# Sharing out the expert sums of a pipelined four-layer network: what moves from VectorE to ScalarE and GpSimd

## The chip, the cores and the metric

The kernel runs on one core of one Trainium2 chip. The metric is the device time of one execution in microseconds (us); the median of several runs is compared. PE is TensorE, DVE VectorE, ACT ScalarE, POOL GpSimd, and SP is SyncE, which issues all DMAs here.

## The reference

32 sequences of 256 tokens with 128 channels pass through four layers, each followed by a residual sum and a layer norm:

- A: attention with 16 heads of 8 channels and a bias that falls with distance (values `v` have a bias; the output projection has one too);
- B: a mixture of 8 experts, two chosen for each token, plus one shared expert; each expert is `silu(x W1) * (x W3) W2`;
- C: attention over shifted copies of the sequence, with a gate;
- D: a second mixture of 8 experts, two chosen for each token, each expert one 128x128 matrix:

```python
logits = xf @ gate_w.T
w, sel = jax.lax.top_k(logits, TOP_K)
w = jax.nn.softmax(w, axis=1)
w_full = w_full.at[jnp.arange(n)[:, None], sel].add(w)
expert_out = jnp.einsum('nc,edc->ned', xf, expert_w)
out = jnp.einsum('ne,ned->nd', w_full, expert_out)
```

`w_full` is zero for the experts that were not chosen; the kernel computes all eight and weighs them.

## The kernel before, in words

One sequence is one element `e`; 256 tokens are two tiles (`TT` = 2) of 128. The layers are cut into stages, and `LAG` (line 40) says how many passes after an element's first stage each stage runs. Pass `t` runs stage A1 on element t, the score maxima S on t-1, A2 and A3 on t-2, B on t-3, B2 and C1 on t-4, Cs and C2 on t-5, D on t-6, and its norm D2 on t-7. So 39 passes are issued; from pass 7 to pass 31 all stages are present. `ORDER` (line 48) writes by hand the order of the steps on each engine within a pass: `pe`, `act`, `dve`, `pool` and `sp`. An engine works through its list in order and waits on semaphores for what a step needs. Whoever stands behind a waiting step waits too.

The parts that matter here:

- **A1.** PE computes q, k (A1.qk) and v (A1.v) of an element. ACT copies q and k to SBUF four times, in float32 and rounded to bf16 (A1.qk, lines 645 to 655). DVE subtracts the rounded part (A1.rest, line 897), ACT rounds the rest (A1.mid), DVE subtracts again (A1.lo, line 908). SP stores the three bf16 parts (A1.part.0 to .2, line 324) and loads them back as rows (A1.rows), from which S and ST are computed one and two passes later. DVE adds the bias to v while copying it from PSUM into `Vz` (A1.v, line 902).
- **S.** For each of 16 heads PE computes scores into one of two banks (S.s.k), and DVE takes the row maximum (S.max.k, line 1021). S.s.k waits for S.max.(k-2).
- **A2.** PE computes the transposed scores (A2.ST.k) into one of three banks, ACT takes the exp (A2.exp.k, line 698), and PE multiplies by `Vz` (A2.PV). The three banks are shared in turn by ST, D.y, B.ab and B.y; `take` (line 382) makes PE wait until the last user of a bank has read it.
- **B.** PE computes two products per expert (B.ab.n), ACT the silu (L708), DVE the product (B.wu.n, L1031), PE the second matrix (B.y.n, two experts to a bank), DVE the weighted sum (B.acc.n, L974).
- **C.** POOL multiplies keys and queries (C1.prod, L1093), PE sums (C1.sc); the softmax over shifts is Cs (Cs.mx, Cs.exp, Cs.sum, Cs.wT); SP stores the weights (Cs.dw) and loads them spread out (Cs.wb, C2.wb), 1 MB each; DVE multiplies them with values (C2.pv, L917), POOL adds them up (C2.add, L1085), DVE applies the gate (C2.gt, L1002), PE projects (C2.out, L443).
- **D.** PE multiplies the tokens with two experts at a time into a bank (D.y.n, n = 0 to 3). DVE then takes 4 steps for each n (D.acc.n, lines 942 to 957): expert by expert and tile by tile, bank times weight plus the running sum in `nD["y"]`. The first step starts from `x3` and must wait until ACT has normalised the element before out of the same `nD["y"]` (D2.nm, line 739, `actND`). D2.mom takes mean and variance of the sum.
- **Norms.** N.root.0 to .3 compute the inverse roots of all four norms of a pass on DVE; ACT then applies them (A3n.nm, C2n.nm, B2.nm, D2.nm, line 739).

At the start, SP loads the first constants, among them `bv0`, the bias of v, broadcast to all partitions by two DMAs (line 297), and PE, ACT and DVE wait for all of them. ACT's functions need two tables, one for exp and one for silu and tanh, so there are two table loads in a pass.

## Time and profile before

| what | value |
|---|---|
| runs | 1558.98, 1559.63, 1560.1 us, median 1559.63 |
| profiled execution | 1561.28 us; its span, first to last instruction, 1559.5 us |
| busy in the span | PE 1392.1 (89%), DVE 1319.1 (85%), ACT 843.3 (54%), POOL 660.3 (42%) |
| mean granted TensorE clock | 0.970 of full speed |
| moved by DMA | 145.90 MB, 94 GB/s in the mean |

A matmul's end is modelled: its length is longer than the distance to the next one, so two score matmuls of 0.27 and 0.22 us follow each other at 0.11 and 0.06. For PE the starts are to be read. An instruction row says: start, length, engine, line, operation, output and inputs, how many of them were merged, and in brackets the idle time of the engine before it and what ended it.

### The profile page before, as it was taken

Reading aid. Unit: us, or ns where it says so; the run is one execution under the profiler, and the core shown is the slowest. Engines: PE = TensorE matmul, PEld = TensorE weight load, DVE = VectorE, ACT = ScalarE, POOL = GpSimd, SP = SyncE. Lnnn points to the kernel's source line nnn. Section 1 sums busy time; section 2 is a strip of 40 time slices with the busy share of each in tenths; the row PEclk is TensorE's granted clock in tenths of the full one; section 3 lists DMA queues with packets and bytes.
Section 4 is the critical chain, followed back from the end, with each engine's and each line's share of the span. In section 5 each row is a group of like instructions: output and inputs, shape, how many; then the busy total and the mean of one; then the engine's idle time right before and its main releaser. Section 6 shows DMA issues by size and latency. Waiting matters only on the chain.

```text
span 1559.5 us, 34559 instructions
## 1 busy us (share of the span) xinstructions
PE 1392.1 (89%) x11872; PEld 1081.4 (69%) x11872; DVE 1319.1 (85%) x4159; ACT 843.3 (54%) x1806; POOL 660.3 (42%) x484
## 2 busy tenths in 40 slices
...
DMA packets 77931, 145.90 MB, mean 94 GB/s; under 512 B 8747, under 2 KB 64299, under 8 KB 64683
## 3 DMA queue, kind: packets, MB, share of 16 engines
...
## 4 chain that ended last, share of the span: by engine, by line
DVE 39%; PE 38%; issue 10%; DMA 4%; ACT 4%; POOL 1%; DVEq 0%; ACTq 0%; POOLq 0%; SPq 0%
DVE prod L917 8%; PE bPV L495 7%; DVE nBy L974 7%; PE bTU L479 6%; DVE mneg L1021 5%; DVE h L1031 5%; DVE nDy L955 5%; PE bS L538 4%; DMA prod<-d_w 3%; PE bTU L481 3%; PE bTU L550 2%; PE b L419 2%; PE bTU L551 2%; PE bS L541 2%; PE b L436 2%
## 5 line engine op out<-in xcount | busy, mean ns | idle before, releaser
L1085 POOL TENSOR_TENSOR prod<-prod 128x1024 f32<-128x1024 f32 (+2 forms) x160 | 290.0, 1813 | 205.7 <-DVE prod L917 198.1
L1093 POOL TENSOR_TENSOR prod<-kC,qC 128x512 f32<-128x512 f32 x256 | 322.3, 1295 | 125.7 <-ACT kC L672 125.7
L1021 DVE TENSOR_REDUCE mneg<-bS 128x2 bf16<-128x512 f32 x512 | 346.5, 693 | 32.8 <-PE bS L541 32.7
L708 ACT ACTIVATE sil<-bTU,b 128x256 f32<-128x256 f32 x288 | 136.7, 475 | 306.0 <-PE bTU L551 302.9
L698 ACT ACTIVATE P<-bTU 128x512 f32<-128x512 f32 x512 | 279.3, 603 | 11.8 <-PE bTU L481 11.4
L538 PE MATMUL bS<-stack 96*128 96x256 bf16 x1024 | 222.7, 279 | 52.3 <-DVE mneg L1021 46.1
L479 PE MATMUL bTU<-stack 97*128 97x256 bf16 x1024 | 209.8, 276 | 0.4 <-DMA stack<-mT 0.2
L541 PE MATMUL bS<-dist,identh 128*128 128x128 f16 x1024 | 198.9, 222 | 0.0
L917 DVE TENSOR_TENSOR prod<-prod,vC 128x512 f32<-128x512 f32 x256 | 185.0, 776 | 15.1 <-DMA prod<-d_w 15.1
L481 PE MATMUL bTU<-dist,identh 128*128 128x128 f16 x1024 | 192.0, 221 | 0.0
L550 PE MATMUL bTU<-x1T,w 128*128 128x256 f32 x576 | 175.9, 387 | 6.0 <-DVE h L1031 6.0
L538 PEld LDWEIGHTS bS<-stack 96*128 96x128 bf16 x1024 | 101.3, 99 | 109.4 <-DVE mneg L1021 78.2
L551 PE MATMUL bTU<-x1T,w 128*128 128x256 f32 x576 | 171.3, 379 | 0.0
L1099 POOL TENSOR_TENSOR x2b<-x,boc 128x256 f32<-128x256 f32 x32 | 24.5, 764 | 338.9 <-ACT x L739 338.9
L1031 DVE SCALAR_TENSOR_TENSOR h<-bTU,b,sil 128x256 f32<-128x256 f32 x288 | 134.6, 468 | 9.2 <-ACT sil L708 9.1
L521 PE MATMUL bTU<-w,h 128*128 128x128 f32 x1024 | 138.2, 283 | 2.3
L495 PE MATMUL bPV<-P,Vz 128*32 128x256 f32 x2048 | 137.9, 387 | 0.0
L464 PE MATMUL bTU<-ew,x3T 128*128 128x256 f32 x512 | 136.4, 393 | 0.0
L521 PEld LDWEIGHTS bTU<-w,h 128*128 128x128 f32 x1024 | 124.2, 191 | 14.8 <-DVE h L1031 7.5
L479 PEld LDWEIGHTS bTU<-stack 97*128 97x128 bf16 x1024 | 103.5, 101 | 38.6 <-ACT P L698 25.6
L955 DVE SCALAR_TENSOR_TENSOR nDy<-bTU,gc,nDy 128x128 f32<-128x128 f32 x448 | 126.5, 345 | 0.8 <-PE bTU L464 0.8
L974 DVE SCALAR_TENSOR_TENSOR nBy<-bTU,gc,nBy 128x128 f32<-128x128 f32 x448 | 123.9, 343 | 0.0
...
## 6 DMA issues: line engine op xcount, KB each, us to landing
...
```

The costliest lines, as they stand in the source:

```text
L479: mm(o[:, q], stack[e % 3][0:ROW_M + 1, 1, h, kt * 128:kt * 128 + 128], stack[e % 3][0:ROW_M + 1, 0, h, :], start=True, stop=False)
L481: i = mm(o[:, c], identh[:], dist[:], start=False, stop=True)
L495: i = mm(bPV[32 * j:32 * j + 32, half * T:half * T + T], Vz[e % 3][:, kt, 4 * j + rr, :], P[(4 * rr + j) % 8][:, kt, :], start=(rr == 0 an ...
L521: i = mm(o[:, c:c + 128], h9[:, x, tt * 128:tt * 128 + 128], w2[:, expert(x), :], start=True, stop=True)
L538: mm(o[:, qt * T:qt * T + T], stack[e % 3][0:ROW_M, 0, h, qt * 128:qt * 128 + 128], stack[e % 3][0:ROW_M, 1, h, :], start=True, stop=False)
L541: i = mm(o[:, c], identh[:], dist[:], start=False, stop=True)
L698: act_f(P[k % 8][:].rearrange("p a b -> p (a b)"), bTU[turn_bank("ST", k)][:], ACT.Exp, scale=SLOPES[head(k)]).then_inc(actA2.done("exp", ...
L917: v.tensor_tensor(pv[e % 2][:, 2 * p:2 * p + 2, :], wb[e % 2][:, 2 * p:2 * p + 2, :], shifted(vC[e % 2], p), ALU.mult).then_inc(dveC2.done ...
L974: v.scalar_tensor_tensor(nB["y"][:, tt, :], o[:, c:c + 128], gc[:, 0, tt, x:x + 1], x1[:, tt, :] if x == 0 else nB["y"][:, tt, :], ALU.mul ...
L1021: v.tensor_reduce(mneg[:, :, k], bS[k % 2][:].rearrange("p (a b) -> p a b", a=TT), op=ALU.max, axis=AX.X, negate=True).then_inc(dveS.done( ...
L1085: tt_(pv[e % 2][:, to:to + rows_, :], pv[e % 2][:, to:to + rows_, :], pv[e % 2][:, frm:frm + rows_, :], ALU.add).then_inc(poolSum.done("ad ...
L1093: tt_(prod[e % 2][:, 2 * p:2 * p + 2, :], shifted(kC, p), qC[:].unsqueeze(1).to_broadcast([128, 2, T]), ALU.mult).then_inc(poolC1.done("pr ...
```

## The change

In words: of the eight products of D, the even experts 2, 4 and 6 (n = 1, 2, 3) are scaled by ACT out of PSUM into `yD` (step D.ev.n); DVE adds the odd one of the pair on top (D.acc.n, now two steps for n > 0, four for n = 0), so that `yD` holds four partial sums; POOL adds these four up in two instructions (D.sum). A1.rest and A1.lo move from DVE to POOL. A1.v becomes a plain copy by ACT; the bias of v is instead multiplied once with the output matrix (one PE matmul, one DVE addition in pass 2) and added to the output's bias. All five orders are written anew.

```diff
 ORDER = {
     "pe": """
-        A1.qk A1.v S.s.0 S.s.1 A2.ST.0 A2.ST.1 A2.ST.2 S.s.2 A2.ST.3 A2.ST.4 Cs.scT A2.ST.5 S.s.3 A2.ST.6 A2.PV.0
-        B.xT A2.ST.7 A2.ST.8 A2.ST.9 D.xT S.s.4 S.s.5 B.lg D.lg A2.ST.10 A2.ST.11 Cs.wT A2.PV.1 C1.xT S.s.6 A2.ST.12
-        C1.qk A2.ST.13 A2.ST.14 A2.PV.2 A2.ST.15 B.cT S.s.7 D.y.0 B.ab.0 D.y.1 S.s.8 S.s.9 A2.PV.3 S.s.10 B.ab.1
-        B.ab.2 C1.vg S.s.11 B.ab.3 S.s.12 S.s.13 A3.pT B.ab.4 D.y.2 B.ab.5 S.s.14 C1.sc A3.aT D.y.3 B.ab.6 S.s.15
-        B.y.0 A3.out B.ab.7 B.ab.8 B.y.1 B.y.2 M.mT B.y.3 B.z C2.out""",
+        A1.qk A1.v S.s.0 S.s.1 A2.ST.0 A2.ST.1 A2.ST.2 S.s.2 Cs.scT A2.ST.3 A2.ST.4 A2.ST.5 A2.ST.6 A2.PV.0 A2.ST.7
+        A2.ST.8 S.s.3 A2.PV.1 B.xT A2.ST.9 S.s.4 D.xT Cs.wT A2.ST.10 S.s.5 B.lg D.lg C1.xT A2.ST.11 A2.ST.12 C1.qk
+        S.s.6 S.s.7 D.y.0 A2.PV.2 B.cT A2.ST.13 S.s.8 A2.ST.14 S.s.9 A2.ST.15 S.s.10 D.y.1 D.y.2 C1.vg B.ab.0 S.s.11
+        S.s.12 B.ab.1 A2.PV.3 S.s.13 B.ab.2 B.ab.3 A3.pT B.ab.4 B.y.0 S.s.14 C1.sc S.s.15 A3.aT B.ab.5 B.ab.6 B.y.1
+        A3.out B.ab.7 B.ab.8 M.mT B.y.2 D.y.3 B.y.3 B.z C2.out""",
     "act": """
-        A1.qk A2.exp.0 A2.exp.1 A2.exp.2 A2.exp.3 A2.exp.4 A2.exp.5 A3n.nm A2.exp.6 C2n.nm B.xT Cs.exp D.xT A2.exp.7
-        A2.exp.8 B2.nm A2.exp.9 A1.mid Cs.wT A2.exp.10 C1.xT G.ge A2.exp.11 A2.exp.12 C1.qk A2.exp.13 A2.exp.14 B.cT
-        A2.exp.15 D2.nm B.ab.0 B.ab.1 A3.cp B.ab.2 C1.vg B.ab.3 B.ab.4 B.ab.5 A3.aT C1.sc B.ab.6 B.ab.7 B.ab.8 M.mT""",
+        A1.qk A1.v A2.exp.0 A2.exp.1 A2.exp.2 A2.exp.3 A2.exp.4 Cs.exp A2.exp.5 A2.exp.6 A2.exp.7 A1.mid A3n.nm
+        C2n.nm B.xT B2.nm D.xT A2.exp.8 Cs.wT A2.exp.9 C1.xT A2.exp.10 G.ge A2.exp.11 C1.qk A2.exp.12 D2.nm
+        A2.exp.13 B.cT A2.exp.14 A2.exp.15 D.ev.1 D.ev.2 B.ab.0 B.ab.1 C1.vg A3.cp B.ab.2 B.ab.3 B.ab.4 B.ab.5
+        B.ab.6 A3.aT C1.sc B.ab.7 B.ab.8 M.mT D.ev.3""",
     "dve": """
-        B2.res D2.mom A1.rest S.max.0 N.root.0 A1.v N.root.1 S.max.1 N.root.2 N.root.3 Cs.mx S.max.2 S.max.3 Cs.sum
-        S.max.4 G.rank S.max.5 G.weigh A1.lo S.max.6 D.acc.0 S.max.7 S.max.8 D.acc.1 B.wu.0 S.max.9 S.max.10 C2.pv.0
-        B.wu.1 S.max.11 B.wu.2 C2.pv.1 C2.pv.2 C2.pv.3 B.wu.3 S.max.12 A3.rec B.wu.4 D.acc.2 A3.num C2.pv.4 C2.pv.5
-        C2.pv.6 C2.pv.7 S.max.13 B.wu.5 D.acc.3 B.wu.6 S.max.14 B.acc.0 S.max.15 B.wu.7 A3.res B.wu.8 B.acc.1
-        B.acc.2 C2.gt B.acc.3 C2.res""",
+        S.max.0 B2.res D2.mom Cs.mx N.root.0 N.root.1 S.max.1 N.root.2 S.max.2 N.root.3 Cs.sum S.max.3 S.max.4
+        S.max.5 G.rank G.weigh S.max.6 S.max.7 D.acc.0 S.max.8 S.max.9 D.acc.1 S.max.10 D.acc.2 S.max.11 C2.pv.0
+        S.max.12 B.wu.0 B.wu.1 C2.pv.1 C2.pv.2 C2.pv.3 B.wu.2 B.wu.3 A3.rec S.max.13 A3.num B.wu.4 B.acc.0 C2.pv.4
+        C2.pv.5 C2.pv.6 C2.pv.7 S.max.14 B.wu.5 S.max.15 B.wu.6 B.acc.1 A3.res B.wu.7 B.wu.8 B.acc.2 D.acc.3 C2.gt
+        B.acc.3 C2.res""",
     "pool": """
-        A3.xbo C2.xb C1.prod.0 C1.prod.1 C1.prod.2 C1.prod.3 C1.prod.4 C1.prod.5 C1.prod.6 C1.prod.7 C2.add.0
-        C2.add.1 C2.add.2 C2.add.3 C2.add.4""",
+        A1.rest C2.xb A1.lo C1.prod.0 C1.prod.1 C1.prod.2 C1.prod.3 C1.prod.4 C1.prod.5 C1.prod.6 C1.prod.7 C2.add.0
+        A3.xbo C2.add.1 C2.add.2 C2.add.3 C2.add.4 D.sum""",
     "sp": """
-        A3.x Cs.dw A1.part.0 Cs.wb A1.part.1 C2.wb X.xT A1.part.2 A1.rows.0 A1.rows.1 A1.rows.2 M.m D2.out""",
+        Cs.dw Cs.wb C2.wb A3.x A1.part.0 X.xT A1.part.1 A1.part.2 A1.rows.0 A1.rows.1 A1.rows.2 M.m D2.out""",
...
+        yD = sb("yD", [128, E // 2, TT, 128])
...
-            for tt in range(TT):
-                sp.dma_start(bv0[:, tt, :], bass.AP(A["bv0"].tensor, 0, [[0, 128], [1, 128]])).then_inc(ld_first, 16)
...
+                        if k == 0 and e == 0:
+                            pe.wait_ge(ld_const, 16 * N_CONST)
+                            mm(bPV[:, 0:128], bv0[:], wo0[:], start=True, stop=True).then_inc(setup_pe, 1)
...
+                    if what == "A1.v" and (e := r["A1"]) is not None:
+                        act.wait_ge(peA1.sem, peA1.count(e, "v"))
+                        act.wait_ge(pePV.sem, pePV.count(e - 3, "PV", 3))
...
+                        o = bass.AP(Vz[e % 3], 0, [[TT * H * 32, 128], [64, TT * H // 2], [40, 2], [1, HD]])
+                        nc.scalar.copy(o, b7[:, 0:T].rearrange("p (a r d) -> p a r d", r=2,
+                                                               d=HD)).then_inc(actA1v.done("v"), 1)
...
+                    if what == "D.ev" and (e := r["D"]) is not None:
+
+                        act.wait_ge(peD.sem, peD.count(e, "y", n))
+                        if n == 1:
+                            act.wait_ge(dveG.sem, dveG.count(t - LAG["G"], "c"))
+                            act.wait_ge(poolD.sem, poolD.count(e - 1, "all"))
+                        o = bTU[turn_bank("Dy", n)]
+                        for tt in range(TT):
+                            act_f(yD[:, n, tt, :], o[:, tt * T:tt * T + 128], ACT.Identity,
+                                  scale=gc[:, 1, tt, 2 * n:2 * n + 1]).then_inc(actE.done("ev", 2 * n - 2 + tt), 1)
...
+                        o = bTU[turn_bank("Dy", n)]
                         if n == 0:
                             dve.wait_ge(dveG.sem, dveG.count(t - LAG["G"], "c"))
                             dve.wait_ge(actNC.sem, actNC.count(e, "nm", 1))
-                            dve.wait_ge(actND.sem, actND.count(e - 1, "nm", 1))
-                        o = bTU[turn_bank("Dy", n)]
-                        for i in range(4):
-                            x, tt = 2 * n + i // 2, i % 2
-                            if x > 0:
-                                dve.wait_ge(dveD.sem, dveD.count(e, "acc", 4 * n + i - 2))
-                            c = tt * T + i // 2 * 128
-                            v.scalar_tensor_tensor(nD["y"][:, tt, :], o[:, c:c + 128], gc[:, 1, tt, x:x + 1],
-                                                   x3[:, tt, :] if x == 0 else nD["y"][:, tt, :], ALU.mult,
-                                                   ALU.add).then_inc(dveD.done("acc", 4 * n + i), 1)
+                            dve.wait_ge(poolD.sem, poolD.count(e - 1, "all"))
+                            for tt in range(TT):
+                                v.scalar_tensor_tensor(yD[:, 0, tt, :], o[:, tt * T:tt * T + 128], gc[:, 1, tt, 0:1],
+                                                       x3[:, tt, :], ALU.mult, ALU.add).then_inc(dveD.done("acc", tt), 1)
+                        for tt in range(TT):
+                            if n == 0:
+                                dve.wait_ge(dveD.sem, dveD.count(e, "acc", tt))
+                            elif tt == 0:
+                                dve.wait_ge(actE.sem, actE.count(e, "ev", 2 * n - 1))
+                            v.scalar_tensor_tensor(yD[:, n, tt, :], o[:, tt * T + 128:tt * T + 256],
+                                                   gc[:, 1, tt, 2 * n + 1:2 * n + 2], yD[:, n, tt, :], ALU.mult,
+                                                   ALU.add).then_inc(dveD.done("acc", 2 * n + 2 + tt), 1)
                     if what == "D2.mom" and (e := r["D2"]) is not None:
-                        dve.wait_ge(dveD.sem, dveD.count(e, "acc", 15))
+                        dve.wait_ge(poolD.sem, poolD.count(e, "all"))
                         moments(dveDn, e, nD)
...
+                        if k == 0 and r["A2"] == 0:
+                            dve.wait_ge(setup_pe, 1)
+                            v.tensor_tensor(bo0[:], bo0[:], bPV[:, 0:128].unsqueeze(1).to_broadcast([128, TT, 128]),
+                                            ALU.add).then_inc(setup_dve, 1)
...
+                    if what == "A1.rest" and (e := r["A1"]) is not None:
+                        pool.wait_ge(actA1.sem, actA1.count(e, "hi", 1))
+                        tt_(rest[:], qk[:], parts[:, :, 0, :], ALU.subtract).then_inc(poolA1.done("rest"), 1)
+                    if what == "A1.lo" and (e := r["A1"]) is not None:
+                        pool.wait_ge(st_part[2], dma_count(e - 1))
+                        pool.wait_ge(actMid.sem, actMid.count(e, "mid"))
+                        tt_(parts[:, :, 2, :], rest[:], parts[:, :, 1, :], ALU.subtract).then_inc(poolA1.done("lo"), 1)
+                    if what == "D.sum" and (e := r["D"]) is not None:
+
+                        pool.wait_ge(dveD.sem, dveD.count(e, "acc", 9))
+                        tt_(yD[:, 0:2], yD[:, 0:2], yD[:, 2:4], ALU.add).then_inc(poolD.done("half"), 1)
+                        pool.wait_ge(poolD.sem, poolD.count(e, "half"))
+                        pool.wait_ge(actND.sem, actND.count(e - 1, "nm", 1))
+                        tt_(nD["y"][:], yD[:, 0], yD[:, 1], ALU.add).then_inc(poolD.done("all"), 1)
```

ACT's setup in pass 1 ends, as before, with a wait for all of DVE's setup steps; these now include the addition of the folded bias, which DVE does in pass 2.

## Rows read from the trace of the kernel before

**Rows 1.** Busy time in one pass; columns: stretch, length, PE, PEld, DVE, ACT, POOL, PE clock, DMA share, GB/s.
```profile
666.07:710.35 44.28, 42.39 (x373) 33.23 (x372) 40.08 (x128) 26.07 (x56) 20.58 (x15) 1.00 0.38 99
```

**Rows 2.** Table of waits, whole span: who waited for whom, us in total, times, longest.
```profile
DVE nDy L955 <- ACT xout L739: 87.3, 29, 4.4
...
PE bS L538 <- DVE mneg L1021: 46.1, 71, 2.3
PE b L443 <- DVE gat L1002: 41.7, 32, 20.0
```

**Rows 3.** Timeline of DVE in one pass: D.acc.0, C2.pv.0, C2.gt, the next D.acc.0.
```profile
641.47 0.61 DVE L955 SCALAR_TENSOR_TENSOR nDy<-bTU,gc,x 128x128 f32<-128x128 f32 x2 [2.93 <-ACT xout L739]
...
646.36 1.06 DVE L917 TENSOR_TENSOR prod<-prod,vC 128x512 f32<-128x512 f32 x1
...
664.99 0.41 DVE L1002 SCALAR_TENSOR_TENSOR gat<-tg,prod 128x256 f32<-128x256 f32 x1
...
685.75 0.61 DVE L955 SCALAR_TENSOR_TENSOR nDy<-bTU,gc,x 128x128 f32<-128x128 f32 x2 [2.93 <-ACT xout L739]
```

**Rows 4.** Timeline of PE: C2.out, A1.qk, A2.ST.0, A2.ST.1, S.s.2, A2.ST.3.
```profile
665.55 0.68 PE L443 MATMUL b<-woc,gat 128*128 128x128 f32 x4 [0.44 <-DVE gat L1002]
666.07 0.60 PE L401 MATMUL b<-xT,wqk 128*128 128x256 f32 x2
...
668.06 0.27 PE L479 MATMUL bTU<-stack 97*128 97x256 bf16 x1
...
668.40 0.27 PE L479 MATMUL bTU<-stack 97*128 97x256 bf16 x1
...
670.40 0.28 PE L538 MATMUL bS<-stack 96*128 96x256 bf16 x1 [1.16 <-DVE mneg L1021]
...
670.85 0.28 PE L479 MATMUL bTU<-stack 97*128 97x256 bf16 x1
```

**Rows 5.** Timeline of ACT: A1.qk's first copy, the first six exps.
```profile
667.14 0.56 ACT L647 ACTIVATE qk<-b,bqk,qs 128x256 f32<-128x256 f32 x1 [3.76 <-PE b L402]
...
670.20 3.07 ACT L698 ACTIVATE P<-bTU 128x512 f32<-128x512 f32 x6
```

**Rows 6.** Groups of instructions by shape: busy us, mean ns of one, idle before.
```profile
L1093 POOL TENSOR_TENSOR prod<-kC,qC 128x512 f32<-128x512 f32 x256 | 322.3, 1295 | 125.7 <-ACT kC L672 125.7
L1085 POOL TENSOR_TENSOR prod<-prod 128x1024 f32<-128x1024 f32 x96 | 226.2, 2356 | 200.6 <-DVE prod L917 198.1
...
L955 DVE SCALAR_TENSOR_TENSOR nDy<-bTU,gc,nDy 128x128 f32<-128x128 f32 x448 | 126.5, 345 | 0.8 <-PE bTU L464 0.8
...
L739 ACT ACTIVATE x<-nBy,n_b,n_r 128x128 f32<-128x128 f32 x64 | 28.2, 499 | 0.0
...
L1099 POOL TENSOR_TENSOR x2b<-x,boc 128x256 f32<-128x256 f32 x32 | 24.5, 764 | 338.9 <-ACT x L739 338.9
...
L897 DVE TENSOR_TENSOR qk<-qk,parts 128x512 f32<-128x512 f32 x32 | 21.3, 666 | 19.4 <-ACT parts L654 19.4
...
L663 ACT COPY x1T<-b 128x256 f32<-128x256 f32 x32 | 11.5, 358 | 0.5 <-PE b L419 0.2
```

**Rows 7.** Timelines while filling and draining: first matmul, pass 5, pass 33, pass 34.
```profile
8.93 1.22 PE L401 MATMUL b<-xT,wqk 128*128 128x256 f32 x2 [8.93 <-DMA bv<-in_bv]
...
159.72 1.66 DVE L917 TENSOR_TENSOR prod<-prod,vC 128x512 f32<-128x512 f32 x1 [2.89 <-DMA prod<-d_w]
...
1397.86 0.61 DVE L955 SCALAR_TENSOR_TENSOR nDy<-bTU,gc,x 128x128 f32<-128x128 f32 x2 [4.39 <-ACT xout L739]
...
1429.49 0.72 DVE L1050 TENSOR_REDUCE sC<-ds 128x32 f32<-128x544 f32 x1 [2.45 <-ACT ds L743]
```

**Rows 8.** Timeline of SP's DMA queue: the last row loads of an element, issued.
```profile
650.95 2.02 SPq L336 DMA_DIRECT2D stack<-d_parts  x3
```

**Rows 9.** Timeline of POOL: the eight products; the four last adds, after C2.pv.7.
```profile
638.49 10.06 POOL L1093 TENSOR_TENSOR prod<-kC,qC 128x512 f32<-128x512 f32 x8 [3.71 <-ACT kC L672]
...
656.59 6.95 POOL L1085 TENSOR_TENSOR prod<-prod 128x1024 f32<-128x1024 f32 x4 [3.03 <-DVE prod L917]
```

**Rows 10.** C2.pv's line: shortest, median and longest duration in ns.
```profile
L917 DVE TENSOR_TENSOR prod<-prod,vC x256: 675/689/2023, 159.7 to 1529.7; 128x512 f32<-128x512 f32 x128
```

57 lines of the change are left out of this document (25 added, 32 removed).

## The prediction, made before the changed kernel was run

> **What bounds the kernel now.** The kernel repeats one pass, so I first took the busy times of one whole pass [rows 1]. It lasts 44.28 us, with PE busy 42.39, DVE 40.08, ACT 26.07 and POOL 20.58. PE's clock is fully granted there (1.00). The reader should see two nearly full engines and two half empty ones. No order of the steps can bring a pass under PE's 42.39, so at most 1.89 us of it are to be had.
>
> Next, the table of waits [rows 2]. DVE's largest is for ACT's xout: 87.3 us in 29 waits, 3.0 each. PE's own are for a row maximum on DVE (46.1) and for C2.gt (41.7, most of it in the last passes).
>
> The timelines of one pass give the places. DVE stops 2.93 us before D.acc.0 and again one pass later, 685.75 - 641.47 = 44.28 [rows 3]: D.acc.0 overwrites nDy, which D2.nm still reads, and D2.nm stands late in ACT's order. PE then runs into what DVE owes it. It idles 0.44 before C2.out, which wants C2.gt, and 1.16 before S.s.2, which wants S.max.0 [rows 4]; S.max.0 stands behind B2.res, D2.mom and A1.rest. Count t from A1.qk at 666.07. A1.qk, A1.v and two S steps take 1.99, and a score step 0.34 (668.06 to 668.40) [rows 4]. Three ST steps therefore end at t = 3.01, and S.s.2 starts at 4.33: a stall of 1.32 (the shown idle is shorter, since the last matmul's tail counts as busy). ACT limits the same stretch: it begins A1.qk at t = 1.07 and, after four copies and a table load, the first exp at 4.13; six exps take 3.07, one each 0.49 if the last is 0.6 long [rows 5].
>
> **The change, part by part, per pass.** Times t in the new pass come from walking the new orders by hand, each engine's steps one after the other at the rows' durations. *DVE loses* six D.acc steps (345 ns), A1.rest (666), A1.lo (of the same size, taken alike) and A1.v (128x256, as long as C2.gt's 0.41 [rows 3]): 2.07 + 0.67 + 0.67 + 0.41 = 3.82 us [rows 6]. Of 44 us DVE is then idle for 44 - (40.08 - 3.82) = 7.7. By itself this is worth nothing until PE's waits shrink, since PE is the fuller engine.
>
> *DVE's wait* goes. D.acc.0 now writes yD and waits for D.sum of the pass before. D.sum starts with the end of D.acc.3, about 1 us before the next pass, and takes 2.2, so it ends near t = 1.1; D2.mom, the first to need it, comes behind S.max.0 and B2.res at t = 3.5. Queued behind D2.mom on DVE are Cs.mx and the roots, for which ACT's Cs.exp waits: 2.4 us of cover, beyond which each us is lost. What is late next is D.ev: D.acc.1 cannot start before ACT has scaled D.y.1. I put that wait near 2 us, on a DVE that has the time; behind it stand S.max.10, which PE needs 0.6 later, and on ACT, behind D.ev.2, the table load and the first silu.
>
> *ACT gains* six scalings and A1.v. A pair of 128x128 activations with pointers for scale and bias is 2 x 0.484 to 0.499 long and costs 0.87 overlapped; the copy of 128x256 costs 0.36 [rows 6]. Three pairs and the copy make 2.97, so ACT goes from 26.1 to 29 of 44: not the bound. But A1.v stands before the table load, on the path to the first exp. Bounds for its delay: 0.24 (overlapped with its neighbour) and 0.56 (the slowest of that size, A1.qk's [rows 5]); I take 0.30, nearest to a plain copy.
>
> *POOL gains* A1.rest and A1.lo (128x512, no such row with bf16 output; nearest 1.30, bounds 0.76 for half the size and 2.4 for twice) and D.sum, 1.30 + 0.76 [rows 6]. That is 4.7 us, POOL from 20.6 to 25.3. A1.rest starts when the copies end, t = 2.9, and A1.mid on ACT needs it only near 9. A1.lo now waits behind C2.xb, which waits for B2.nm, and lands near t = 14; before, it stood behind G.weigh on DVE, later than that, so nothing is late. Behind A1.lo on POOL stand the products, which wait for C1.qk near t = 16.7 anyway. On SP, A1.part.0 and A3.x are moved behind Cs.wb and C2.wb. All these transfers leave within some 6 us of each other in both orders, so I price the move at nothing. Its cover: the last row loads were issued by 652.97 [rows 8], and S.s.0, the first to use the rows, starts behind A1.qk and A1.v of the next pass, about 1.3 after 666.07 [rows 4], 14 us later. If that is gone, each us late is a us of the pass. C2.gt needs the four last adds, 6.95 after C2.pv.7 [rows 9]; they end about 0.5 before C2.gt's turn.
>
> *PE's new waits.* S.max.0 is now first on DVE, so the 1.32 goes. What is late next is the first exp: t = 4.43, and a bank is free 0.65 after an exp starts (670.20 to 670.85) [rows 4, 5], so 5.08. PE has 3.01 + 0.34 for S.s.2 + 0.45 for Cs.scT to do until then: stall about 1.25. ST.4 to ST.6 then follow exps at 0.49 against 0.34: 0.45, where the order before lost about 0.25. PV.1 and B.xT now sit right behind exp 7 and A3n.nm: 0.4, an estimate from the exp spacing. At the end C2.out still waits: from the end of D.y.3, D.ev.3 (0.2 + 0.87), D.acc.3 (0.6) and C2.gt (0.56 until C2.out, 664.99 to 665.55 [rows 3, 4]) make 2.2, against B.y.3 and B.z, 1.9: 0.3. Sum: 1.25 + 0.2 + 0.4 + 0.3 = 2.15. Removed: 1.32, C2.out's 0.44 with its tail 0.6, and some 0.5 of smaller waits for maxima (46.1 less 28 x 1.16, over 28 passes [rows 2]): 2.4. Gain 0.3 us per pass, between a loss of 0.1 (A1.v at 0.56 and few of the small waits saved) and 1.2; 27 full passes: 8 us.
>
> *Filling and draining.* PE's first matmul waits 8.93 us for the two broadcast loads of bv0 [rows 7]; without them about 3 less. POOL's slower subtractions give back 1.2 in the first pass, and ACT's setup now waits in pass 2 for the folded bias, which comes after that pass's first PE steps (1.99 [rows 4]) where ACT began at 1.07, and one DVE step: 1.8 with hops. The two cancel. In pass 5 C2.pv.0 waited 2.89 for its load [rows 7]; it now comes later: 2.9 saved. In the drain, D.acc.0's 4.39 wait falls where DVE is the bound (I take 3 of it), and Cs.mx moves ahead of the roots, so that the exp's 2.45 wait [rows 7] runs beside them (3.5 over three passes). At the very end D.sum is exposed: 1.30 + 0.76, a hop, and the last scaled pair: 2.7 lost. Together 6.7 saved.
>
> **The sum.** The profiled execution took 1561.28, its span 1559.5. 1561.28 - 8 - 6.7 = 1546.6; the median of the runs shown, 1559.63, lies 1.65 below the profiled one, so about 1545. I say 1544.
>
> **The rivals.**
> *Full relief (faster).* If the exp phase packs better than I walk it and the tail wait vanishes, a pass is 43.1: 1.2 x 27 + 6.7 = 39, so 1521. For it: DVE's 7.7 us of slack. Against it: the table load and A1.v are on ACT's path whatever DVE does.
>
> *Nothing (no change).* What S.s.2 and C2.out gain goes to the exp phase in full, and filling and draining gain 1 instead of 6.7: 1559. For it: PE is the fuller engine and not one matmul is removed.
>
> *The tail collides (slower).* D.sum starts on POOL the moment D.acc.3 is done, which is when C2.gt starts on DVE, and C2.gt reads two tensors from SBUF. C2.pv.0, of that kind, takes 1.06 [rows 3] where it starts under POOL's products (638.49 to 648.55 [rows 9]), against a median of 689 ns and a worst of 2023 [rows 10]. The same worst ratio, 2.9, on C2.gt's 0.41 is 0.8 more; if C2.gt waits out the whole first sum of 1.30, it is 1.3. All of it falls on C2.out, at the head of PE's next pass. It decides from 0.7 per pass up, where 27 x (0.7 - 0.3) eats the 6.7 and passes the measurement's bound. At 0.8 to 1.3: 27 x 0.5 to 27 x 1.0, less 6.7, or 1566 to 1580; 1572 in the middle. Against it: the overlap may be only 0.2 us, and the smaller collision (1.06 for 0.69) costs C2.gt just 0.2. The Trainium skill, "GPSIMD Engine Reference", section "8. Key points", says that GpSimd shares its SBUF interfaces with VectorE and that VectorE instructions with two SBUF inputs contend. By that rule, the trace agrees in C2.pv.0; the other operations that DVE keeps beside the new POOL work read PSUM and one tensor, and the rule leaves them alone.
>
> *Not what it says.* D.ev could need a table load between exps and silus. The same function runs between exps as the norms' scaling in the kernel before without one, so I give this no chance of its own.
>
> **How the numbers follow.** Forecast, 1533 to 1554: 0.45. Full relief, down to 1506: 0.22. Nothing, 1555 to 1563: 0.14. Collision, 1564 to 1585: 0.19. The range leaves out the lowest part of the second and the upper half of the last: 1513 to 1570. About 0.2% (3 us) can be told from no change: faster, below 1556.5, is 0.45 + 0.22 + 0.03 = 0.70; same is 0.11; slower, 0.19. The forecast's own range is 1533 to 1554.
>
> **What would show it.** Right: no wait of DVE for xout; a wait of D.acc.1 for D.ev near 2 us; PE's wait before S.s.2 gone and one of about 1.2 before ST.3 for exp; passes of 43.9 to 44.0; C2.gt near 0.41 to 0.6. Wrong: C2.gt above 1 us or passes above 44.3 (the collision); passes near 43 (full relief); S.s.0 waiting for the stack's loads, or DVE for D.sum, which I priced at nothing.

## The result, and the profile of the changed kernel

The changed kernel takes 1555.36 us (median of 20 runs, 1554.17 to 1560.6), the kernel before 1559.48 (20 runs). The ratio is 0.9979, 95% interval [0.9971, 0.9986]: 0.2% faster, where 1.0% was forecast. The profiled execution took 1558.27 us, its span 1556.5, against 1561.28 and 1559.5.

Three stretches say where the 3.0 us came from. They are cut at the starts of A1.qk, which PE's timeline gives for every pass.

| stretch | before | after | difference | forecast |
|---|---|---|---|---|
| start to pass 7 | 222.46 | 227.36 | +4.9 | -2.9 |
| passes 7 to 30 | 1064.27 | 1060.60 | -3.7 | -8 (for 27 passes) |
| pass 31 to the end | 272.7 | 268.5 | -4.2 | -3.8 |

A full pass is now 44.19 us long where it was 44.28; the rest of the 3.7 is two passes of the kernel before that were 45.00 long. Busy times of one whole pass, columns as in [rows 1]:

```profile
669.30:713.52 44.22, 42.55 (x374) 33.11 (x373) 38.33 (x119) 28.10 (x63) 24.53 (x20) 1.00 0.39 100
```

VectorE is busy 1.75 us less, not 3.82: steps that overlap count less here than their mean lengths, and one step became longer (below). The table of waits, as [rows 2]:

```profile
DVE yD L966 <- ACT yD L704: 67.8, 68, 3.0
...
PE bTU L483 <- ACT P L722: 35.7, 31, 2.9
...
PE b L444 <- DVE gat L1013: 32.0, 5, 19.8
```

VectorE no longer waits for xout; it waits for D.ev instead. PE hardly waits for the row maximum any more (2.5 in all, 46.1 before); it waits for the exp P. The timelines of the same pass, PE, then VectorE, ScalarE and GpSimd, answer to [rows 3, 4, 5, 9]:

```profile
672.32 0.27 PE L544 MATMUL bS<-stack 96*128 96x256 bf16 x1
...
672.65 0.60 PE L573 MATMUL b<-ident,scs 128*128 128x128 f32 x4
674.35 0.28 PE L483 MATMUL bTU<-stack 97*128 97x256 bf16 x1 [1.09 <-ACT P L722]
...
679.84 0.41 PE L420 MATMUL b<-ident,x 128*128 128x128 f32 x2 [0.30 <-ACT x L763]
...
699.87 1.16 PE L527 MATMUL bTU<-w,h 128*128 128x128 f32 x8 [0.15 <-DVE h L1046]
...
713.00 0.68 PE L444 MATMUL b<-woc,gat 128*128 128x128 f32 x4
```

```profile
691.68 0.61 DVE L966 SCALAR_TENSOR_TENSOR yD<-bTU,gc,yD 128x128 f32<-128x128 f32 x2 [1.63 <-ACT yD L704]
...
694.49 1.74 DVE L925 TENSOR_TENSOR prod<-prod,vC 128x512 f32<-128x512 f32 x1
...
699.34 0.86 DVE L1046 SCALAR_TENSOR_TENSOR h<-bTU,b,sil 128x256 f32<-128x256 f32 x2
...
712.42 0.43 DVE L1013 SCALAR_TENSOR_TENSOR gat<-tg,prod 128x256 f32<-128x256 f32 x1
```

```profile
672.00 0.39 ACT L668 COPY Vz<-b 128x256 f32<-128x256 f32 x1
672.40 1.28 ACT L722 ACT_TABLE_LOAD   x1
673.70 2.56 ACT L722 ACTIVATE P<-bTU 128x512 f32<-128x512 f32 x5
```

```profile
668.39 1.38 POOL L1099 TENSOR_TENSOR yD<-yD 128x512 f32<-128x512 f32 x1 [0.32 <-DVE yD L966]
...
672.20 1.16 POOL L1091 TENSOR_TENSOR qk<-qk,parts 128x512 f32<-128x512 f32 x1 [1.63 <-ACT parts L660]
...
686.05 9.63 POOL L1125 TENSOR_TENSOR prod<-kC,qC 128x512 f32<-128x512 f32 x8 [2.57 <-ACT kC L686]
```

S.s.2 starts at t = 672.32 - 669.30 = 3.02, 1.3 earlier than before, and ST.3 at 5.05, 0.27 later than before (4.78). The stall has changed its place. For PE's stalls I take the distance of two starts less the shortest that the two traces have for such a pair (for C2.out, which waits throughout before, the shortest behind a matmul of that kind), as a mean of 15 full passes. Before: S.s.2 1.32, other maxima 0.55, C2.out 0.60, the exps' pace 0.26. After: ST.3 1.25, the exps' pace 0.42, B.xT 0.37, C2.out 0.23, and two that the prediction does not have: 0.32 before B.y.0 (699.87) and 0.19 before A3.out.

C2.pv.0 is the line to remember. It takes 1.74 where the same instruction later takes 0.68. GpSimd's eight products end at 686.05 + 9.63 = 695.68, C2.pv.0 at 696.23. It stands ahead of B.wu.1 and B.wu.2, for which B.y.0 waits.

Filling, in PE's, ScalarE's and VectorE's timelines of pass 2, and in busy times of four stretches (columns as in [rows 1], PE's clock the third from the end):

```profile
45.30 0.28 PE L483 MATMUL bTU<-stack 97*128 97x256 bf16 x1 [2.89 <-ACT P L722]
```

```profile
41.33 0.56 ACT L653 ACTIVATE qk<-b,bqk,qs 128x256 f32<-128x256 f32 x1 [2.40 <-issue]
```

```profile
40.82 0.42 DVE L1031 TENSOR_TENSOR bo<-bo,bPV 128x256 f32<-128x256 f32 x1 [1.61 <-PE bPV L475]
```

```profile
42.00:46.80 4.80, 1.91 (x17) 1.02 (x17) 1.15 (x2) 4.77 (x10) 1.15 (x1) 1.00 0.93 325
46.90:50.20 3.30, 3.30 (x25) 1.50 (x24) 0.00 (x0) 1.31 (x3) 0.00 (x0) 0.50 0.10 34
...
63.95:70.70 6.75, 6.40 (x28) 5.07 (x29) 2.65 (x10) 2.38 (x7) 0.95 (x1) 0.50 0.08 22
...
101.55:141.18 39.63, 37.91 (x339) 28.88 (x338) 25.44 (x81) 23.41 (x50) 13.29 (x12) 0.96 0.14 46
```

ScalarE's setup waits for VectorE's addition of the folded bias, so its first copy of pass 2 comes at t = 41.33 - 36.09 = 5.24 (before: 3.20). PE idles 2.89 before ST.3, and at 46.8 its granted clock falls from 2.4 to 1.2 GHz, and again at 63.9. It falls once more at 108.3 in pass 4, for 3.4, after PE has idled there for the exps:

```profile
106.59 0.28 PE L483 MATMUL bTU<-stack 97*128 97x256 bf16 x1 [1.53 <-ACT P L722]
```

In the kernel before the clock stays at 1.00 from 41 us to the draining. Passes 2, 3 and 4 take 29.72, 35.74 and 39.63 us instead of 25.13, 33.78 and 37.38.

### The profile page after: what moved, and what is told of

It is laid out like the page before. It is cut to its first block, busy times and chain, and to the rows that moved or that the text cites. A ratio compares the mean times of both kernels' runs of the same rounds, so it can differ in the third digit from the quotient of the medians.

```text
span 1556.5 us, 34694 instructions
## 1 busy us (share of the span) xinstructions
PE 1400.7 (90%) x11874; PEld 1082.3 (70%) x11874; DVE 1261.4 (81%) x3872; ACT 908.7 (58%) x2030; POOL 788.9 (51%) x612
## 4 chain that ended last, share of the span: by engine, by line
PE 61%; DVE 13%; issue 11%; ACT 7%; DMA 4%; POOL 2%; SPq 2%; DVEq 0%; ACTq 0%; POOLq 0%
PE bTU L527 7%; PE bTU L483 7%; PE bTU L465 6%; DVE prod L925 6%; PE bS L544 4%; PE bTU L556 4%; PE bTU L557 4%; PE bPV L501 4%; PE b L565 3%; DMA prod<-d_w 3%; PE bTU L485 3%; DVE h L1046 2%; PE bS L547 2%; POOL prod L1117 2%; ACT x L763 2%
## 5 line engine op out<-in xcount | busy, mean ns | idle before, releaser
L1125 POOL TENSOR_TENSOR prod<-kC,qC 128x512 f32<-128x512 f32 x256 | 312.7, 1263 | 88.7 <-ACT kC L686 88.7
L722 ACT ACTIVATE P<-bTU 128x512 f32<-128x512 f32 x512 | 288.9, 606 | 48.7 <-PE bTU L485 44.4
L483 PE MATMUL bTU<-stack 97*128 97x256 bf16 x1024 | 216.3, 276 | 35.8 <-ACT P L722 35.7
L925 DVE TENSOR_TENSOR prod<-prod,vC 128x512 f32<-128x512 f32 x256 | 202.0, 838 | 7.8 <-DMA prod<-d_w 7.8
L527 PE MATMUL bTU<-w,h 128*128 128x128 f32 x1024 | 141.5, 282 | 9.2 <-DVE h L1046 9.2
L527 PEld LDWEIGHTS bTU<-w,h 128*128 128x128 f32 x1024 | 129.6, 192 | 28.1 <-DVE h L1046 21.3
L1046 DVE SCALAR_TENSOR_TENSOR h<-bTU,b,sil 128x256 f32<-128x256 f32 x288 | 128.6, 470 | 10.5 <-ACT sil L732 10.3
L966 DVE SCALAR_TENSOR_TENSOR yD<-bTU,gc,yD 128x128 f32<-128x128 f32 x256 | 77.4, 344 | 67.8 <-ACT yD L704 67.8
```

What stands on the lines that cost most here:

```text
L483: mm(o[:, q], stack[e % 3][0:ROW_M + 1, 1, h, kt * 128:kt * 128 + 128], stack[e % 3][0:ROW_M + 1, 0, h, :], start=True, stop=False)
L527: i = mm(o[:, c:c + 128], h9[:, x, tt * 128:tt * 128 + 128], w2[:, expert(x), :], start=True, stop=True)
L722: act_f(P[k % 8][:].rearrange("p a b -> p (a b)"), bTU[turn_bank("ST", k)][:], ACT.Exp, scale=SLOPES[head(k)]).then_inc(actA2.done("exp", ...
L925: v.tensor_tensor(pv[e % 2][:, 2 * p:2 * p + 2, :], wb[e % 2][:, 2 * p:2 * p + 2, :], shifted(vC[e % 2], p), ALU.mult).then_inc(dveC2.done ...
L1125: tt_(prod[e % 2][:, 2 * p:2 * p + 2, :], shifted(kC, p), qC[:].unsqueeze(1).to_broadcast([128, 2, T]), ALU.mult).then_inc(poolC1.done("pr ...
```

## The experiments

Each is the changed kernel or the kernel before with one edit (9 to 11 join several), and is compared with runs of the kernel before on the same chip. The changed kernel stands at 1555.4.

**1. ScalarE's setup without the wait for the folded bias.**

```diff
                 act.wait_ge(setup_act, SETUP_ACT)
-                act.wait_ge(setup_dve, SETUP_DVE)
+                act.wait_ge(setup_dve, SETUP_DVE - 1)
```

> The changed kernel, with one edit: ScalarE's setup in pass 1 waits for 21 of VectorE's setup steps instead of 22, so no longer for the addition of the folded bias, which ScalarE never reads. Theory (this wait is where the filling loses): ScalarE's first copy of pass 2 comes 2.0 us earlier, PE's 2.89 us idle before the fourth transposed score step shrinks to about 1, the granted clock is 1.00 in passes 2 to 4 (0.91, 0.93 and 0.96 now), and passes 2 to 4 together are 4 to 8 us shorter: 1555.4 becomes 1547 to 1551. Rival A (the wait costs what I priced it at, 1.8 us, and the lowered clock has another cause): the clock stays low somewhere in passes 2 to 4, and the time is 1553 to 1554. Rival B (GpSimd's slower subtractions set the pace of filling): no difference that can be measured.

1551.01 us, ratio 0.9953 [0.994, 0.9965]: 4.4 less than the change. PE's timeline, and the busy times of the rest of pass 2 and of passes 3 and 4:

```profile
44.07 0.28 PE L483 MATMUL bTU<-stack 97*128 97x256 bf16 x1 [0.59 <-ACT P L722]
```

```profile
41.50:62.58 21.08, 18.18 (x198) 11.79 (x196) 12.00 (x22) 12.32 (x23) 3.00 (x3) 0.99 0.45 165
62.58:96.51 33.93, 32.72 (x296) 25.88 (x296) 24.43 (x77) 18.94 (x41) 3.00 (x3) 1.00 0.18 58
96.51:136.20 39.69, 37.90 (x339) 28.91 (x338) 25.44 (x81) 23.39 (x50) 13.29 (x12) 0.96 0.15 46
```

The idle time shrinks from 2.89 to 0.59, the clock stays up in passes 2 and 3, and these take 25.69 and 33.93: 4.0 and 1.8 less. The wait itself is 2.04 of it; the rest goes with the clock. Pass 4 did not follow: 39.69, at 0.96 as in the changed kernel. So the theory holds for two passes of three. Pass 4 still has the 1.53 before ST.3, and the clock falls behind it here too (103.2 to 106.6). With the exp table loaded early (experiment 3) that wait is gone, the clock stays at 1.00, and pass 4 is shorter than in the kernel before:

```profile
103.52:140.40 36.88, 36.43 (x339) 28.35 (x338) 25.45 (x81) 23.47 (x51) 13.29 (x12) 1.00 0.15 50
```

In experiment 7 pass 4 has the same wait and no fall of the clock, and takes 38.30. So of the 2.3 that the change loses in pass 4 some 1.3 goes with the clock; without the wait for the exps the rest is gone too.

**2. C2.pv.0 behind B.wu.1.**

```diff
-        S.max.5 G.rank G.weigh S.max.6 S.max.7 D.acc.0 S.max.8 S.max.9 D.acc.1 S.max.10 D.acc.2 S.max.11 C2.pv.0
-        S.max.12 B.wu.0 B.wu.1 C2.pv.1 C2.pv.2 C2.pv.3 B.wu.2 B.wu.3 A3.rec S.max.13 A3.num B.wu.4 B.acc.0 C2.pv.4
+        S.max.5 G.rank G.weigh S.max.6 S.max.7 D.acc.0 S.max.8 S.max.9 D.acc.1 S.max.10 D.acc.2 S.max.11
+        S.max.12 B.wu.0 B.wu.1 C2.pv.0 C2.pv.1 C2.pv.2 C2.pv.3 B.wu.2 B.wu.3 A3.rec S.max.13 A3.num B.wu.4 B.acc.0 C2.pv.4
```

> The changed kernel, with one edit: on VectorE C2.pv.0 stands behind B.wu.1 instead of ahead of S.max.12, so that it starts when GpSimd's eight products are over. Theory (C2.pv.0 takes 1.75 us beside the products where 0.68 is its own length, and so B.wu.2 is late for B.y.0, which costs PE 0.32 a pass): C2.pv.0 takes 0.7, PE's wait before B.y.0 goes, a pass is 43.85 to 44.0 instead of 44.19, the time 5 to 8 us less. Rival (PE meets the next late value a little further on, as it did with the waits that the change removed): C2.pv.0 is short and the wait before B.y.0 gone, but the pass stays at 44.1 to 44.2 and the time within 2 us.

1542.58 us, ratio 0.9894 [0.9878, 0.9909]: 12.8 less than the change, by moving one step; the theory had 5 to 8. VectorE's timeline of a full pass:

```profile
690.89 1.04 DVE L1046 SCALAR_TENSOR_TENSOR h<-bTU,b,sil 128x256 f32<-128x256 f32 x2
691.85 2.49 DVE L925 TENSOR_TENSOR prod<-prod,vC 128x512 f32<-128x512 f32 x4
694.25 0.91 DVE L1046 SCALAR_TENSOR_TENSOR h<-bTU,b,sil 128x256 f32<-128x256 f32 x2
```

Four C2.pv now take 2.49 together, 0.6 each. PE's stall before B.y.0 is gone and the pass is 43.68 long, 0.51 less; 0.32 is that stall, the rest two smaller ones beside it, before A3.pT (0.08) and S.s.14 (0.11). Passes 7 to 30 together are 12.3 shorter, nearly all of the gain.

**3. The exp table loaded at the end of the pass before; 4. the same in the kernel before.** One addition behind ScalarE's last step of a pass:

```diff
+                if r["B"] is not None and stages(t + 1)["A2"] is not None:
+                    nc.scalar.activation(warm[:], qs0[:], ACT.Exp)
```

> The changed kernel, with one addition: at the end of each of ScalarE's passes an exp of one column into a scratch buffer that nothing reads, so that the table load falls into ScalarE's idle time of 2.6 us ahead of the next pass instead of ahead of the first exp. Theory (the stall of 1.32 us that the change took from S.s.2 has come back as the 1.25 us before A2.ST.3, because the first exp stands behind four copies, A1.v and the table load; so this path, not VectorE, bounds the head of the pass): the first exp starts at 3.15 after A1.qk instead of 4.40, the stall before A2.ST.3 all but goes, and as the norms, which B.xT needs, come earlier only by some 0.55, a pass is 43.4 to 43.7 instead of 44.19: 13 to 21 us less, 1534 to 1542. Rival (PE's stalls are only handed on, whatever ends first): the 1.25 appears again before B.xT and the score steps, a pass is 44.0 to 44.2, and the time within 5 us.

> The kernel before, with the same addition at the end of ScalarE's passes. Theory (in the kernel before, S.s.2 and the first exp were late by nearly the same amount, 4.33 and 4.78 after A1.qk, so that removing one shows the other): S.s.2 still waits 1.3 us for S.max.0, only what comes after it gains, 0.1 to 0.35 a pass, 3 to 9 us less. The gain is less than half of what the same addition gives the changed kernel. Rival (the table load alone bounds the head of the pass in both kernels): the same gain in both, 13 us or more.

In the changed kernel 1538.33 us, ratio 0.9869 [0.9856, 0.9883], 17.0 less than the change. In the kernel before 1558.54, ratio 0.9996 [0.9987, 1.0005], nothing. ScalarE and PE of the changed kernel with the early load (A1.qk starts at 617.47):

```profile
615.78 1.28 ACT L778 ACT_TABLE_LOAD   x1
617.08 0.20 ACT L778 ACTIVATE warm<-qs 128x1 f32<-128x1 f32 x1
...
620.41 2.58 ACT L723 ACTIVATE P<-bTU 128x512 f32<-128x512 f32 x5
```

```profile
627.40 0.41 PE L421 MATMUL b<-ident,x 128*128 128x128 f32 x2 [0.81 <-ACT x L764]
```

ScalarE and PE of the kernel before with the early load (A1.qk at 618.76):

```profile
621.46 1.58 ACT L699 ACTIVATE P<-bTU 128x512 f32<-128x512 f32 x3
```

```profile
623.10 0.28 PE L539 MATMUL bS<-stack 96*128 96x256 bf16 x1 [1.16 <-DVE mneg L1023]
```

The first exp moves from t = 4.40 to 2.94 in the one and from 4.13 to 2.70 in the other. Where S.max.0 stands first on VectorE, PE uses it: the stall before ST.3 is gone, 0.5 of it comes back before B.xT (0.37 to 0.88), and the pass is 43.57. Where S.s.2 still waits 1.16 for S.max.0, the pass stays at 44.26. I had expected 3 to 9 us even there; what PE gained up to PV.0 (0.16) it lost before B.xT and D.xT. The Trainium skill, "ScalarE: Activation LUTs", section "What ACT_TABLE_LOAD costs", puts a switch of tables at 1.28 us for the load and 1.38 for a drain, 2.66 together. The load agrees; but taking the switch off the path moved the first exp by only 1.46, so here the measurement decides for about 1.3 to 1.5.

**5. A1.rest and A1.lo back on VectorE** (and off GpSimd's order).

```diff
-        S.max.0 B2.res D2.mom Cs.mx N.root.0 N.root.1 S.max.1 N.root.2 S.max.2 N.root.3 Cs.sum S.max.3 S.max.4
-        S.max.5 G.rank G.weigh S.max.6 S.max.7 D.acc.0 S.max.8 S.max.9 D.acc.1 S.max.10 D.acc.2 S.max.11 C2.pv.0
+        S.max.0 B2.res D2.mom Cs.mx N.root.0 N.root.1 S.max.1 N.root.2 S.max.2 N.root.3 A1.rest Cs.sum S.max.3 S.max.4
+        S.max.5 G.rank G.weigh A1.lo S.max.6 S.max.7 D.acc.0 S.max.8 S.max.9 D.acc.1 S.max.10 D.acc.2 S.max.11 C2.pv.0
```

> The changed kernel, with A1.rest and A1.lo back on VectorE (A1.rest behind N.root.3, A1.lo behind G.weigh). Theory (of VectorE's load only what stands between S.max.0 and N.root.3 and just ahead of B.wu.2 and C2.gt reaches PE; the rest of its 6 us of slack is waiting for PE): a pass stays at 44.1 to 44.3, filling passes 0 and 1 lose 0.3 to 0.5 each since VectorE subtracts in 0.67 and not in 1.16, and the time is 1553 to 1558. Rival (what the change wins is VectorE's load, 1.33 of it here): passes of 44.7 to 45.5, 1570 to 1590.

1562.33 us, ratio 1.0012 [1.0001, 1.0024]: 7 more than the change, between theory and rival. The pass is 44.27. ScalarE and PE:

```profile
637.76 0.62 ACT L673 CAST parts<-qk 128x512 bf16<-128x512 f32 x1 [0.47 <-DVE qk L952]
```

```profile
639.31 0.41 PE L420 MATMUL b<-ident,x 128*128 128x128 f32 x2 [0.89 <-ACT x L763]
```

A1.mid (637.76) waits for A1.rest, and A3n.nm stands behind A1.mid on ScalarE, so B.xT comes later: 0.96 instead of 0.37. That the pass is only 0.08 longer, as the theory has it, is luck: GpSimd's products also start later, C2.pv.0 now falls between two of them, and the 0.51 that it costs in the changed kernel (experiment 2) is gone:

```profile
653.96 0.78 DVE L925 TENSOR_TENSOR prod<-prod,vC 128x512 f32<-128x512 f32 x1
```

So A1.rest on VectorE costs 0.59 a pass at this place, through a wait in ScalarE's queue. Elsewhere PE's stalls are no longer than in the changed kernel, but for 0.07 before C2.out: it is the wait that costs, not VectorE's load. In the profiles the kernel is 4.5 longer than the changed one: 2.1 in the filling and 3.4 in passes 7 to 30, 1.7 of it in two long passes, less 1.0 in the draining. So filling gained nothing: pass 0 took 9.03, against 9.09, and in both PE waits at its end for the next `xT`, not for the subtractions.

**6. A second sum buffer alone, in the kernel before** (D2.mom and D2.nm read the same buffer).

```diff
-                            dve.wait_ge(actND.sem, actND.count(e - 1, "nm", 1))
+                            dve.wait_ge(actND.sem, actND.count(e - 2, "nm", 1))
...
-                            v.scalar_tensor_tensor(nD["y"][:, tt, :], o[:, c:c + 128], gc[:, 1, tt, x:x + 1],
+                            v.scalar_tensor_tensor(yDD[e % 2][:, tt, :], o[:, c:c + 128], gc[:, 1, tt, x:x + 1],
```

> The kernel before, with two buffers for D's sum in place of one, so that D.acc.0 waits for D2.nm of two elements back: VectorE's wait of 2.93 us a pass goes, and nothing else of the change is in it. Theory (S.s.2's wait of 1.32 hangs on C2.out of the pass before, through C2.res, B2.res and D2.mom, and stays; only PE's smaller waits for maxima, 0.55 together, and a part of C2.out's 0.6 go): a pass is 43.4 to 44.0 instead of 44.28, 8 to 24 us less than 1559. Rival A (VectorE's wait passes to PE in full): S.s.2's wait shrinks too, a pass is 42.9 or less, over 35 us less. Rival B (VectorE merely waits elsewhere, for PE, and nothing reaches PE): 44.2 to 44.3, within 3 us.

1552.12 us, ratio 0.9953 [0.9939, 0.9967], just short of the theory's 8 us: better than the whole change, with no work moved. VectorE and PE of one pass:

```profile
636.48 0.61 DVE L958 SCALAR_TENSOR_TENSOR yDD<-bTU,gc,x 128x128 f32<-128x128 f32 x2 [2.53 <-PE bTU L466]
```

```profile
621.53 0.28 PE L540 MATMUL bS<-stack 96*128 96x256 bf16 x1 [1.16 <-DVE mneg L1024]
```

VectorE's 2.93 us for xout became 2.53 for D.y on PE. Only PE's 0.32 before one score step went; the pass is 43.94 and S.s.2's wait stays. The draining is 0.9 shorter.

**7. The changed kernel with D's whole sum on VectorE** (the steps of the kernel before, into two buffers by turns; D.ev and D.sum go, all other orders stay).

```diff
-                            v.scalar_tensor_tensor(yD[:, n, tt, :], o[:, tt * T + 128:tt * T + 256],
-                                                   gc[:, 1, tt, 2 * n + 1:2 * n + 2], yD[:, n, tt, :], ALU.mult,
-                                                   ALU.add).then_inc(dveD.done("acc", 2 * n + 2 + tt), 1)
+                            v.scalar_tensor_tensor(yDD[e % 2][:, tt, :], o[:, c:c + 128], gc[:, 1, tt, x:x + 1],
+                                                   x3[:, tt, :] if x == 0 else yDD[e % 2][:, tt, :], ALU.mult,
+                                                   ALU.add).then_inc(dveD.done("acc", 4 * n + i), 1)
...
-                        tt_(yD[:, 0:2], yD[:, 0:2], yD[:, 2:4], ALU.add).then_inc(poolD.done("half"), 1)
```

> The changed kernel with D's whole sum back on VectorE: 16 steps as in the kernel before, into two buffers by turns; no scaling on ScalarE, no sum on GpSimd; all orders else those of the changed kernel. Theory (the second buffer and the orders do what the change does; the scaling puts D.ev in VectorE's way, 1.6 us at D.acc.1 and 0.5 at D.acc.3, about as long as the six steps that it saves): a pass is 43.9 to 44.3, the time within 5 us of 1555. Rival (relieving VectorE of six steps is what the change lives on): 2.07 more on VectorE makes passes of 44.6 to 46, over 1570.

1548.5 us, ratio 0.993 [0.9917, 0.9944], 6.9 less than the change, a little more than the theory's 5. The pass is 44.15, within 0.04 of the change's: six steps more on VectorE cost nothing there. The draining takes 262.7 instead of 268.5. The changed kernel's last C2.gt and last D2.mom, VectorE then GpSimd:

```profile
1530.64 1.47 DVE L1013 SCALAR_TENSOR_TENSOR gat<-tg,prod 128x256 f32<-128x256 f32 x1 [6.50 <-POOL prod L1117]
...
1550.22 0.49 DVE L822 BATCH_NORM_STATS2 nDst<-nDy 128x6 f32<-128x128 f32 x2 [2.18 <-POOL nDy L1102]
```

```profile
1530.57 1.26 POOL L1099 TENSOR_TENSOR yD<-yD 128x512 f32<-128x512 f32 x1
```

The same two on VectorE in this experiment:

```profile
1522.72 0.42 DVE L1003 SCALAR_TENSOR_TENSOR gat<-tg,prod 128x256 f32<-128x256 f32 x1 [5.97 <-POOL prod L1100]
...
1539.34 0.49 DVE L815 BATCH_NORM_STATS2 nDst<-yDD 128x6 f32<-128x128 f32 x2
```

D.sum exposed at the end is 2.18; 2.7 was forecast, with the last scaled pair. But for the last four elements D.sum also begins just before C2.gt (0.07 in the rows), which then takes 1.47 to 1.51 instead of 0.42, with C2.out on PE behind it.

**8. That collision in every pass:** B.acc.3 ahead of C2.gt, so that D.sum is always under way first.

```diff
-        C2.pv.5 C2.pv.6 C2.pv.7 S.max.14 B.wu.5 S.max.15 B.wu.6 B.acc.1 A3.res B.wu.7 B.wu.8 B.acc.2 D.acc.3 C2.gt
-        B.acc.3 C2.res""",
+        C2.pv.5 C2.pv.6 C2.pv.7 S.max.14 B.wu.5 S.max.15 B.wu.6 B.acc.1 A3.res B.wu.7 B.wu.8 B.acc.2 D.acc.3
+        B.acc.3 C2.gt C2.res""",
```

> The changed kernel with B.acc.3 ahead of C2.gt on VectorE, so that in every pass GpSimd's D.sum is under way when C2.gt starts (now it starts 0.16 us after C2.gt). This is the collision that I had as the slower rival, made on purpose. Theory (an instruction of VectorE with two SBUF inputs that finds one of GpSimd's under way hardly moves until that one ends; begun first, it is not held up): C2.gt takes 0.6 to 1.5 us instead of 0.415 in the full passes, as it does in the last pass now (1.47), and with the 1.1 of B.acc.3 ahead of it PE's wait before C2.out grows by 1.3 to 2.2, passes of 45.4 to 46.4, 1588 to 1615. Rival (the two instructions share the memory with little loss, and 1.47 has another cause): C2.gt stays at 0.41 to 0.5, only B.acc.3 is added, passes of 45.2 to 45.4, 1582 to 1588.

1593.52 us, ratio 1.0199 [1.0177, 1.0222]; the pass is 45.47 and PE's stall before C2.out 1.53. GpSimd and VectorE:

```profile
591.24 1.26 POOL L1099 TENSOR_TENSOR yD<-yD 128x512 f32<-128x512 f32 x1 [0.32 <-DVE yD L966]
```

```profile
592.11 0.68 DVE L1013 SCALAR_TENSOR_TENSOR gat<-tg,prod 128x256 f32<-128x256 f32 x1
```

C2.gt takes 0.67 to 0.68 in all full passes. It ends at 592.79, 0.29 behind D.sum (592.50); in the last pass above at 1532.11, 0.28 behind D.sum (1531.83), though D.sum had a start of 0.87 in the one and of 0.07 in the other; C2.pv.0, twice the size, ends 0.55 behind the last product in the changed kernel. Each ran only when GpSimd's instruction was over. In the changed kernel's full passes C2.gt begins 0.16 before D.sum and takes 0.41 to 0.43; there D.sum is the longer one (1.38 for 1.26).

**9 and 10. What the experiments point to.** All of 1, 2 and 3, and A3.aT ahead of B.ab.6 on ScalarE; then the same with D's sum on VectorE as in 7.

```diff
-        B.ab.6 A3.aT C1.sc B.ab.7 B.ab.8 M.mT D.ev.3""",
+        A3.aT B.ab.6 C1.sc B.ab.7 B.ab.8 M.mT D.ev.3""",
```

> The changed kernel with the three edits together (ScalarE's setup waits for 21 steps; C2.pv.0 behind B.wu.1; the early exp for the table load) and a fourth: A3.aT ahead of B.ab.6 on ScalarE, for the 0.19 us that PE waits before A3.out. Theory (these are separate places of one pass, so the gains add): 44.19 less 0.51, 0.62 and 0.1 to 0.19 gives passes of 42.85 to 43.0, filling 4.4 less, 1515 to 1521. Rival (one late value is handed to the next, gains overlap): passes of 43.3 to 43.6, 1530 to 1538.

> The four edits together, and D's whole sum on VectorE as in the run before (16 steps into two buffers, no scaling on ScalarE, no sum on GpSimd). Theory (in a full pass the scaling is worth nothing, in the draining it costs 6 us, because there D.acc waits for D.ev, D2.mom for D.sum, and C2.gt runs into D.sum): passes of 42.7 to 42.9 as with the four edits alone, draining 259 to 261 instead of 265.6, 1507 to 1511. Rival (with PE's stalls gone VectorE is the next bound, and its 2.07 us of D steps count now): passes of 43.2 or more, 1520 or more.

1513.95 us, ratio 0.9706 [0.969, 0.9722], and 1506.79, ratio 0.9659 [0.9641, 0.9677]. Busy times of a full pass, the four edits first, then the second kernel:

```profile
559.76:602.59 42.83, 41.91 (x373) 33.18 (x372) 37.29 (x119) 28.25 (x64) 24.48 (x20) 1.00 0.39 103
```

```profile
560.15:602.93 42.78, 41.92 (x374) 33.16 (x372) 38.73 (x125) 26.41 (x58) 22.39 (x17) 1.00 0.39 103
```

44.19 - 0.51 - 0.62 - 0.19 = 42.87: the gains add. In the second kernel VectorE is busy 1.4 us more a pass, the pass is no longer for it, and its draining is 260.9 instead of 265.6.

**11. B2.res ahead of S.max.0, on top of that.**

```diff
-        S.max.0 B2.res D2.mom Cs.mx N.root.0 N.root.1 S.max.1 N.root.2 S.max.2 N.root.3 Cs.sum S.max.3 S.max.4
+        B2.res S.max.0 D2.mom Cs.mx N.root.0 N.root.1 S.max.1 N.root.2 S.max.2 N.root.3 Cs.sum S.max.3 S.max.4
```

> As the run beside it, and B2.res ahead of S.max.0 on VectorE, where VectorE waits 0.41 us for the first maximum's scores. Theory (the 0.88 us that PE still waits before B.xT hangs on VectorE's chain from C2.res to N.root.3, ScalarE being idle 0.41 before A3n.nm): the chain ends 0.4 earlier, S.s.2 waits 0.1 to 0.2 more, a pass is 0.2 to 0.35 shorter, 5 to 10 us less than the run beside it. Rival (S.s.2 hands the delay of S.max.0 on): no difference beyond 2 us, or up to 8 us slower.

1508.18 us, ratio 0.9667 [0.965, 0.9685]: no gain. VectorE's 0.41 before S.max.0 became 0.44 before Cs.mx, for PE's Cs.scT, and PE's 0.87 before B.xT stayed. The theory fell, the rival holds.

## Why the prediction was wrong, by its own steps

**What held.** The wait for xout went. D.acc.1 waits 1.63 for D.ev (near 2). S.s.2's wait went and ST.3 took it over: 1.25 forecast, 1.25 measured, with the first exp at t = 4.40 (4.43). The exps' pace cost 0.42 (0.45), B.xT 0.37 (0.4), C2.out 0.23 (0.3). D2.mom does not wait for D.sum in a full pass, S.s.0 does not wait for the moved loads: both priced at nothing, rightly. The small stalls removed were 0.55 (0.5).

**Failed: PE's new waits, summed to 2.15.** 0.51 us were missing: 0.32 before B.y.0 and 0.19 before A3.out. So a pass gained 0.1 and not 0.3; some smaller stalls went the other way. The first comes from C2.pv.0. The rows of the kernel before showed it at 1.06 under the products, and I used that only as evidence for C2.gt. I did not walk where it would land in the new order: just behind the start of the last product, so that it waits out almost all of one, 1.74. Experiment 2 shows it, worth 0.51 a pass with what follows.

**Failed: the filling, -2.9, measured +4.9.** The start came 4.46 earlier (3 forecast). The first pass lost 0.81 (1.2 forecast), but not to GpSimd's subtraction: it took as long with that on VectorE (experiment 5), as PE waits there for the next `xT`. Pass 1 lost 1.0, no more than it varies: 21.5 to 23.0 in the kernel before and experiments 4 and 6, 21.9 to 24.0 in the others. The term for ACT's setup, 1.8, had the right wait, 2.04, and only that. Behind the idle time that it leaves on PE the clock fell, and passes 2 and 3 lost 6.6 together; experiment 1 gives 5.8 of it back. Pass 4 lost 2.3 more, by PE's 1.53 for the exps and the clock that fell behind it, which the prediction has for the full passes alone; experiment 3 gives it back. Pass 5 gained 1.5, not 2.9.

**Right by cancelling: the draining, -3.8, measured -4.2.** The second buffer gives 0.9 there (experiment 6; 3 forecast). D.ev and D.sum cost 5.8 (experiment 7; 2.7 forecast), for I had D.sum only at the very end and not beside C2.gt. If these add, about 9 are left for the other edits, the new orders among them, against 3.5 for Cs.mx; which of them it was is not shown. That the total is near the forecast is luck.

**The rivals.** The collision was real and had the right price (C2.gt waits out GpSimd's instruction, 1.3 at most; 1.05 measured), but in full passes C2.gt is first by 0.16 us. It struck where I had not put it, at C2.pv.0 and in the draining. "Nothing" came nearest in time, for its reason in part: S.s.2's 1.32 went to the exps as 1.25. Full relief did not fail on PE's work: with the four edits a pass is 42.83, under the 43.1 that I had for it. Nor was PE's busy time, 42.39, the floor of a pass that I took it for: it is 41.91 there, with the same matmuls. A part of PE's waits counts as busy (S.s.2's stall of 1.32 shows as 1.16 of idle time).
